# Multiplications of the identity by itself in TensorE's waits, in a chain of attention, expert and rounding stages

**Profile.** The page is one execution under the profiler, slowest core; times in us unless marked ns, Lnnn a source line. Parts: engine busy times, 40 slices in busy tenths (PEclk is TensorE's granted clock), DMA queues, the critical chain, the costliest instruction groups (busy, mean ns, idle before and its releaser), DMA issues. The chain is left out here.

```text
span 680.0 us, 10983 instructions; the slowest of 8 cores (676.4 to 680.0 us)
## 1 busy us (share of the span) xinstructions
PE 587.5 (86%) x4171; PEld 349.0 (51%) x4171; DVE 411.1 (60%) x978; ACT 299.5 (44%) x556; POOL 138.0 (20%) x130
## 2 busy tenths in 40 slices
PE   4897899979688999999999999888988967399973
PEld 2796643355354454444445445553336536267763
DVE  3455674535378757867776674676454255753456
ACT  1531455735275345435335434256566333154521
POOL 3012000210224535553553452200030000000000
PEclk9899857989879999999999999985999976599986
DMA  9300000000200010000000000000000000300000
GB/s 270 129 1 1 1 1 1 1 2 1 77 1 1 1 40 1 1 8 33 1 1 1 0 1 2 2 0 1 1 2 0 1 0 1 112 2 1 1 1 8
DMA packets 1988, 12.11 MB, mean 18 GB/s; under 512 B 144, under 2 KB 912, under 8 KB 1680
## 3 DMA queue, kind: packets, MB, share of 16 engines
q1 hardware_dynamic: 1936, 11.41, 5.3%
HBM read 11.28 MB, written 0.13 MB: 17 GB/s over the span
## 5 line engine op out<-in xcount | busy, mean ns | idle before, releaser
L1850 DVE TENSOR_REDUCE NM<-banks 128x1 bf16<-128x512 f32 (+3 forms) x128 | 59.8, 491 | 46.7 <-PE banks L458 44.4
L1787 ACT ACTIVATE probs<-banks 128x512 f32<-128x512 f32 (+1 forms) x75 | 39.4, 528 | 76.5 <-PE banks L467 68.4
L944 DVE TENSOR_REDUCE Qp<-banks 128x2 bf16<-128x1024 f32 (+1 forms) x64 | 50.4, 827 | 36.6 <-PE banks L700 36.3
L465 PE MATMUL banks<-Q,K 97*128 97x512 f32 (+3 forms) x128 | 46.0, 454 | 0.0
L465 PE MATMUL banks<-Q,Qp 97*128 97x512 f32 (+3 forms) x128 | 46.0, 458 | 0.0
L480 PE MATMUL banks<-probs,ones 128*32 128x512 f32 (+3 forms) x192 | 41.9, 440 | 0.0
L834 ACT ACTIVATE big<-banks 128x1024 f32<-128x1024 f32 (+1 forms) x36 | 31.7, 884 | 22.8 <-PE banks L719 22.8
L396 POOL COPY A<-g16b 128x512 f32<-128x512 f32 x9 | 5.5, 610 | 161.7 <-DVE g16b L390 161.7
L422 PE MATMUL banks<-X,tables_sb 128*128 128x128 f32 x200 | 29.1, 310 | 5.6 <-PEq L624 1.8
L416 ACT ACT_TABLE_LOAD x17 | 21.8, 1283 | 27.5 <-PEq L108 14.7
L422 PEld LDWEIGHTS banks<-X,tables_sb 128*128 128x128 f32 x200 | 27.7, 222 | 8.2 <-issue 7.7
(11 more groups left out here) (434 smaller groups left out, 1480.5 us busy)
## 6 DMA issues: line engine op xcount, KB each, us to landing
weights_sb<-weights SPq DMA_DIRECT2D x1, 4526.0 KB, 22.9
big<-s_weights SPq DMA_DIRECT2D x1, 1856.0 KB, 8.7
big<-m_weights SPq DMA_DIRECT2D x1, 1280.0 KB, 7.3
big<-m_weights SPq DMA_DIRECT2D x2, 640.0 KB, 4.7
tables_sb<-tables SPq DMA_DIRECT2D x1, 985.0 KB, 9.7
weights_sb<-weights SPq DMA_DIRECT2D x1, 832.0 KB, 7.0
X<-x SPq DMA_DIRECT2D x1, 256.0 KB, 3.2
out<-big SPq DMA_DIRECT2D x1, 128.0 KB, 1.9
```

The lines of the kernel that those rows point to most:

```text
L465: pe.matmul(bank[:, at:at + WIDTH[kt]], k[:, kt * P:(kt + 1) * P], q[:, kt * P:SEQ], start=(n == 0), stop=False, skip_group_check=True)
L944: dve.tensor_reduce(q_parts[:, n:n + 2, MAX_COL:MAX_COL + 1], item_banks(item)[:, :, at:at + (i + 1) * P], AX.X, ALU.max, negate=True).the ...
L1787: act.activation(probs(k)[:, UNIT_AT[u]:UNIT_AT[u] + cols], m.ps[2 + n % 2][:, 0:cols], ACT.Exp, scale=scale).then_inc(s["probs"], 1)
L1850: dve.tensor_reduce(m.NM[:, i, 96:97], m.ps[place % 2][:, 0:(i + 1) * P], AX.X, ALU.max, negate=True).then_inc(s["maxed"], 1)
```

**Starting point.**

| what | before |
|---|---|
| time, median of 3 runs | 685.76 us (682.44 to 699.21) |
| the profiled execution: its own time | 681.79 us |
| its span on the slowest core (6 of 0 to 7) | 680.0 us |
| spans of the eight cores | 676.4 to 680.0 us |
| TensorE busy (matmul) | 587.5 us, 86%, 4171 instructions |
| VectorE busy | 411.1 us, 60% |
| ScalarE busy | 299.5 us, 44% |
| GpSimd busy | 138.0 us, 20% |
| mean granted TensorE clock, core 6 | 0.905 |

**Task.**

```python
x = x + linear_attention(layernorm(x))      # 16 heads of 8
x = x + ffn(layernorm(x))                   # softmax attention, 16 heads of 8; then 4 experts, top 2
x = x + mla(layernorm(x))                   # 16 heads of 96, three attentions mixed by gates, rows by top 32
x = x + ffn(layernorm(x))
x = x + gated_attention(layernorm(x))       # 2 heads of 64, chunks of 128 with a carried state
x = x + quantized_linear(layernorm(x))
x = x + capped_attention(layernorm(x))      # 16 heads of 64, tanh cap
x = x + quantized_linear(layernorm(x))

def _mx_quantize(t, eps=1e-30):             # blocks of 32, a grid of 6 bits
    blocks = t.reshape(rows, K // 32, 32)
    scales = jnp.maximum(jnp.max(jnp.abs(blocks), axis=-1) / 7.5, eps)
    q = _nearest_on_grid(blocks / scales[..., None], grid)
    return (q, scales)
# quantized_linear: (xq * xs) @ (wq * ws).T + bias
```

**Modification.** A new helper `fill` multiplies the identity by itself a given number of times into a bank that nothing reads then. It is called ahead of TensorE's waits in `project` (before the last group and behind it), at the end of the experts, in the openings and between the steps of the MLA preparation and the gated attention, in the quantized linear stage behind the bias (36 times, 28 in the last stage), and ahead of the capped attention's output projection. The `keep_warm` of FFN attention ahead of the first transposes of keys and queries goes from 20 to 29.

```diff
--- before.py
+++ after.py
@@ linear_attention, TensorE
-                project(pe, m, s, m.ps[7], m.w["a_wo"], started=True)
+                project(pe, m, s, m.ps[7], m.w["a_wo"], m.ps[0], 8, started=True)
@@
+def fill(pe, m, bank, times):
+
+    for _ in range(times):
+        pe.matmul(bank[:, 0:P], m.ident, m.ident, start=True, stop=True, skip_group_check=True)
+
+
-def project(pe, m, s, bank, weights, started=False):
+def project(pe, m, s, bank, weights, free, times, started=False):
 
     for g in range(NG):
+        if g == NG - 1:
+            fill(pe, m, free, times)
         pe.wait_ge(s["normed"], g + 1)
         for t in range(NT):
             mm = pe.matmul(bank[:, t * P:(t + 1) * P], m.Aall[:, g, t * P:(t + 1) * P],
                            weights[:, g * P:(g + 1) * P], start=(g == 0 and t == 0 and not started),
                            stop=(g == NG - 1), skip_group_check=True)
     mm.then_inc(s["out_sum"], 1)
+    fill(pe, m, free, 4)
@@ ffn_attention, TensorE
-                keep_warm(pe, m, m.ps[5], 20)
+                keep_warm(pe, m, m.ps[5], 29)
 
                 turn("kq", 0)
...
-                project(pe, m, s, m.ps[6], m.w["f_wo"])
+                project(pe, m, s, m.ps[6], m.w["f_wo"], m.ps[5], 3)
@@ experts, TensorE, at the end
+                pe.wait_ge(s["hidden"], len(HIDDEN))
+                fill(pe, m, m.ps[5], 5)
@@ mla_prepare, TensorE
+                fill(pe, m, m.ps[7], 14)
                 ln_tensor(pe, m, s, 0)
+                fill(pe, m, m.ps[7], 2)
 
                 pe.wait_ge(s["ln_yt"], 1)
...
+                fill(pe, m, m.ps[7], 8)
                 pe.wait_ge(s["gates_in"], 1)
...
                 mm.then_inc(s["gate_mean"], 1)
+                fill(pe, m, m.ps[7], 6)
...
                 mm.then_inc(s["turned"], 1)
+                fill(pe, m, m.ps[4], 3)
@@ gated_attention, TensorE
+                fill(pe, m, m.ps[7], 14)
                 ln_tensor(pe, m, s, 0)
+                fill(pe, m, m.ps[7], 2)
 
                 pe.wait_ge(s["ln_yt"], 1)
...
+                fill(pe, m, m.ps[7], 5)
                 pe.wait_ge(s["heads_laid"], 2)
...
+                fill(pe, m, m.ps[7], 9)
                 pe.wait_ge(s["alpha_mean"], 1)
@@ quantized_linear, TensorE, behind the bias
+                fill(pe, m, m.ps[7], 36 if out_row is None else 28)
                 for h in range(HALVES):
                     pe.wait_ge(s["ready"], h + 1)
@@ capped_attention, TensorE, ahead of the output projection
+                fill(pe, m, m.ps[6], 12)
                 for g in range(PAIRS):
                     pe.wait_ge(s["normed"], g + 1)
```

**After the run.** The kernel now needs 1.2% less time.

| what | before | after |
|---|---|---|
| time, median of 4 runs | 685.01 us (682.44 to 699.21) | 675.9 us (674.61 to 689.3) |
| ratio of after to before | | 0.9876, 95% interval 0.9843 to 0.9909: same at 2% |
| span of the profiled execution, cores | 676.4 to 680.0 us | 667.5 to 672.8 us |
| median span of the eight cores | 678.25 us | 670.15 us |
| mean granted clock, cores | 0.905 to 0.920 | 0.954 to 0.963 |

What follows compares the result with a forecast made beforehand. Openings were taken as bound by VectorE's chains plus TensorE at the low clock. Openings, rounding and projections give about 13 us, FFN attention 5: from about 684, minus 18, 666 us; 697 us if the fills ran at the low clock.

Steps and rivals of the forecast that it cites:

- half of the gain of FFN attention: FFN attention's stretch at 0.50: without the clock's fall each of two stages would save about 5 us; half, 5, counted.
- the projections ahead of the first FFN attention: The first FFN attention's projections were put at 2 us of gain.
- The gated attention: Its opening's transposes and projections, 9.6 us at about the low level, give about 2.5 us; later pieces another 2.5.
- The rounding: 36 fills take 8.3 of 9.37 us of rounding; the tail of 1.12 + 2.07 us gives 1.5, the second 0.8.
- a slower end: Fills at the low clock, 0.52 us each: 36 overrun the rounding by 9 us, others add some; 697 us.
- The MLA opening: Fills in the opening of the MLA stage were put at 2.5 us of gain.
- The last output projections: The last projections were put at 1 us of gain.

**Why the prediction was wrong.**

The prediction said 666 us, 18 less than before, by fills that keep TensorE's clock at 2.4 GHz where real matmuls follow a wait. The measured time is 675.9 us (ratio 0.9876, 0.9843 to 0.9909). The direction was right, and so was what the fills do in the openings of stages. The gain was about half of the forecast, and the largest error is a step on FFN attention, where the added fills didn't hold the clock.

**The main cause.** The change gained what it did by keeping the clock up in the openings of stages: with the gated attention's fills alone the kernel took 0.9947 (0.9913 to 0.9981) of the time before, and this stage got 2.5 us shorter of the 8.5. It gained no more because in FFN attention the clock fell all the same, some 7 us behind the opening. With 17 more fills inside each of the two FFN attentions the clock stayed at 1.00, the two stages got 4.3 and 3.8 us shorter by the median of cores 0 to 5, and the kernel took 0.9761 (0.9708 to 0.9814) of the time before, 665.8 and 666.5 us. That this is the predicted time is luck: the change as predicted had none of these fills.

By the forecast's own terms, 3.9 of the 9.5 us that didn't come were counted for the two FFN stages, 2.4 for the gated attention, 1.3 for MLA, 1.3 for the two rounding stages and 1 for the last projections; 0.7 came where nothing was counted, in the opening of the capped attention.

**The step that failed: half of the gain of FFN attention.** The prediction saw that a fall of the clock cost each of the two stages 5 us, and that the clock had also fallen behind a wait inside the stage, where the change puts no fill. It counted half of 10 us for the longer opening. But the longer opening alone, 29 multiplications in place of 20, gave nothing that the time shows (ratio 1.0001, 0.9971 to 1.0031; by the medians the first stage stayed and the second got 1.0 us shorter). At the full clock TensorE runs ahead of VectorE's reductions and ScalarE's copies and waits for them, here for 0.45, 0.68 and 0.86 us, by the timeline of the changed kernel's second FFN attention (core 4):

```profile
455.03 0.39 PE L705 MATMUL banks<-Q 48*128 48x384 bf16 x4 [0.45 <-DVE Qp L953]
...
457.08 0.39 PE L724 MATMUL banks<-Q 49*128 49x512 bf16 x2 [0.68 <-ACT Q L809]
457.40 0.29 PE L728 MATMUL banks<-maskkqb,identb 128*128 128x128 bf16 x2
458.55 0.61 PE L678 MATMUL banks<-identb,Qp 128*128 128x128 bf16 x4 [0.86 <-DVE Qp L953]
459.09 0.60 PE L705 MATMUL banks<-Q 48*128 48x512 bf16 x2
```

The clock fell at 457.7 us, as the last of these waits began, and the transposes behind it already take 0.61 us where the same form took 0.39. So the fill at the opening bought a full clock where VectorE set the pace, and lost it before the stretch in which TensorE did. The kernel before had shown that such a full clock buys next to nothing, on cores that the prediction didn't read. The same 5 us of its first FFN attention on core 0 and then on core 2 (busy time of TensorE, its weight loads, VectorE, ScalarE and GpSimd, then the granted clock):

```profile
86.00:91.00 5.00, 4.32 (x30) 2.04 (x28) 4.54 (x8) 1.77 (x3) 0.00 (x0) 0.50 0.00 0
86.00:91.00 5.00, 3.23 (x36) 1.72 (x36) 5.00 (x9) 2.50 (x3) 0.00 (x0) 1.00 0.00 0
```

The stage took 109.93 us on core 0 and 109.59 on core 2. That was a reason to count next to nothing, not half.

The prediction also put 2 us on the projections ahead of the first FFN attention. Before the change the four took 3.75 us on the slowest core, but 2.85 on the other seven, as on all eight after it.

All told the two FFN stages gave 0.6 and 2.5 us by the medians, where 7 were counted, and most of the 2.5 is a gain that the prediction didn't name. On six cores of the kernel before the clock fell behind the attention's output projection, and ten multiplications of an older `keep_warm` ahead of the experts' first transposes ran at half speed. Core 0 of before, then core 4 of the changed kernel:

```profile
515.03 4.10 PE L422 MATMUL banks<-X,tables_sb 128*128 128x128 f32 x20 [0.91 <-PEq L624]
515.48 2.47 PE L422 MATMUL banks<-X,tables_sb 128*128 128x128 f32 x20 [0.30 <-PEq L633]
```

On the two cores of before where they took 2.47 us (3 and 6) the stage took 109.5 us, on the six others 110.8 to 111.4. In the changed kernel, which fills the waits of that output projection, they took 2.47 us on all eight cores; no run has these fills alone.

The Trainium skill, "TensorE: Matmul & The Clock Gate", section "A second HAM failure mode: psum-queue depth-cycling", tells of a kernel in which TensorE's short idle times between groups of matmuls come often enough that its clock swings between the two levels. The trace agrees on the short waits: none of 0.45, 0.68 and 0.86 us is 1 us long, and filling such waits took the fall away. The clock didn't swing here: it fell once and stood at 0.50 for 20 us.

**The gated attention: right in kind, too large on most cores.** The prediction took 5 us from the slowest core's trace, where this stage lasted 31.7 us; on six of the eight cores it lasted 29.2 to 29.3. It also took 9.6 us of transposes and projections to be at the low level, but the last 1.88 us of them weren't: the same two projections took 1.88 us after the change. The others went from 1.24 + 6.46 to 0.60 + 3.70 us. The median gain of the stage is 2.6 us, on that one core 31.72 - 26.69 = 5.0. On the cores with the short gated stage the FFN stage ahead of it was 1.3 to 2 us longer: both together took 140.0 to 141.2 us on every core before and 135.3 to 135.6 after. One core's trace shows one place of the fall, and the sum over two neighbouring stages is steadier than either.

**The rounding: the gain was given back.** The prediction counted 1.5 us for the first rounding stage and 8.3 us for 36 fills at the full clock. The clock had fallen at the end of the gated attention already, so the fills took 11.2 us and ended 1.6 us behind the rounding on the slower cores, which was the mechanism that the prediction named for a slower end, at a smaller size. The stage took 14.97 us by the median, 15.41 before: 0.4 gained, and on three of the eight cores 0.3 to 0.4 lost (15.71 to 15.83). The last rounding stage gave 0.6 where 0.8 was counted.

**The MLA opening: 1.2 us where 2.5 were counted.** The clock did come back, but VectorE set the pace. The same 8 us of this opening before (core 6) and after (core 4):

```profile
192.00:200.00 8.00, 6.12 (x11) 2.35 (x10) 7.41 (x21) 5.70 (x17) 2.72 (x3) 0.59 0.00 1
```

```profile
192.00:200.00 8.00, 6.02 (x25) 2.88 (x23) 7.51 (x19) 5.83 (x12) 3.76 (x3) 1.00 0.00 1
```

The clock went from 0.59 to 1.00 and TensorE issued 25 matmuls in place of 11, while VectorE was busy for 7.41 us of the 8 before and 7.51 after.

**The last output projections: nothing where 1 us was counted.** Ahead of the capped attention's output projection the 12 fills did take the place of a wait of 3 us, but the projection took 6.45 us (core 4) where it took 6.46 before (core 0). The 0.7 us by which this stage got shorter came in its opening, where eight multiplications of an older `keep_warm` stand ahead of the first transposes. Core 0 of before, then core 4 of the changed kernel:

```profile
592.25 3.75 PE L422 MATMUL banks<-X,tables_sb 128*128 128x128 f32 x16 [0.78 <-PEq L2243]
588.30 2.02 PE L422 MATMUL banks<-X,tables_sb 128*128 128x128 f32 x16 [0.78 <-PEq L2263]
```

Without the fills of the two rounding stages, but with the 12 in place, they took 3.75 us again on four cores, and there the stage took 73.3 to 73.5 us, as on all cores before the change (73.3 to 73.6).

**What to carry to other kernels.**

A fill pays where it keeps the clock up for real matmuls that themselves set the pace, so look first for the stretch in which TensorE is wholly busy at 0.50 and the other engines aren't, and go back from there to the waits that let the clock fall; filling only the earlier wait of the opening left that stretch in place. Waits of under 1 us counted here, where several followed one another. A fill that runs at the low clock costs about twice its time and can itself become the delay: eight of the older multiplications took 3.75 us where they took 2.02, and the 36 new ones 11.2 us where 8.3 were counted, so size a fill for the low clock where it can begin there. Where the state of the clock differs from core to core, read a stage as the median over all cores before giving it a price.

**What the runs showed of the hardware.**

The granted clock may stay at 0.50 under work that keeps TensorE busy: in the changed kernel's second FFN attention (core 4) it stood at 0.50 from 458 to 478 us, with TensorE busy 1.45 to 2.00 of every 2 us. A wait of the same length doesn't always end the full clock: on all eight cores of the changed kernel TensorE waited 1.29 us for ScalarE near the end of the first FFN attention, and the clock fell to 0.50 behind it on cores 0, 1 and 4 and stayed at 1.00 on the other five. The same program shows the fall at different moments on the eight cores of one execution; before the change the second FFN stage and the gated attention took about 111.4 and 29.3 us on most cores and 109.5 and 31.7 us on two. The Trainium skill, "TensorE: Matmul & The Clock Gate", section "Part 1: The HAM clock gate (the "warmup" mystery)", says that the moment of the change depends on where a kernel's first matmul lands against a monitor that runs by itself. The spread over the cores agrees with it, but no run here sets that moment.
